# Feed-forward groups of two batches with two quads each, path loads of four chunks, and an earlier start of the filler matmuls

## What was changed

A feed-forward group becomes two batches of two quads, so that the four batch pairs of quads 1 and 2 come first (groups 0 to 3), and those of quads 0 and 3 after them. Tiles of one batch in two quads of a pair stand next to each other in X. PB holds one row for each batch pair, with the 512 tokens in order. The early path loads read four neighbouring chunks of one batch pair (`load_inner`) instead of one chunk of all four pairs, and each has 32 partitions of 4 pieces of 128 bytes, as before; `align` of group g waits for the four loads of its batch pair, where it waited for the eight of its quad. The loads of the two outer quads keep their form, and groups 4 and up wait for all 16 of them. The output is filled with the second bias by four transfers instead of seven. The 14 filler matmuls wait for a count of the backward pass that is reached when the entries of slot 3 are made (`WARM_SLOT = 4`), not for the marks of slots 2 to 9.

```diff
@@ -43,6 +43,7 @@
+WARM_SLOT = 4
@@ -168,8 +169,7 @@
-        PB = R[:, :, :].rearrange("p s w -> p (s w)").bitcast(bf16)[:, 0:NG * 4 * P].rearrange(
-            "p (g t w) -> p g t w", g=NG, t=4)
+        PB = R[:, :, :].rearrange("p s w -> p (s w)").bitcast(bf16)[:, 0:NQ * T].rearrange("p (q n) -> p q n", q=NQ)
@@ -221,7 +221,8 @@
-        path_in = [sem(f"path_in{k}") for k in range(QUADS)]
+        path_in = [sem(f"path_in{q}") for q in range(NQ)]
+        path_in_outer = [sem(f"path_in_outer{j}") for j in range(2)]
@@ -280,13 +281,18 @@
-            return B * QUAD_ORDER.index(k) + b
-        def quad_of(g):
-            return QUAD_ORDER[g // 2]
+            pair, j = divmod(QUAD_ORDER.index(k), 2)
+            return NU // 2 * pair + 2 * b + j
+        def quad_of(g, t):
+            return QUAD_ORDER[2 * (g // NQ) + t // 2]
         def batch_of(g, t):
-            return 4 * (g % 2) + t
+            return 2 * (g % NQ) + t % 2
+        def place_of(g, t):
+            return tile_of(quad_of(g, t), batch_of(g, t))
@@ -302,19 +308,29 @@
-        def load_path(queue, k, h, e, cc):
-            c = CQ * QUAD_ORDER[k] + cc
+        def load_inner(queue, q, h, e):
+            c = CQ
+            row, slot, step = (CH * h + c, c, 1) if e == 0 else (2 * CH + CH * h + CH - 1 - c, c + 1, -1)
+            src = bass.AP(path_dram[e], ((TW * q + row) * SLOTS + slot) * W,
+                          [[W, HR], [(step * SLOTS + 1) * W, 2 * CQ], [1, W]])
+            at = I * h + HR * e
+            dst = PB[at:at + HR, q, W * c:W * c + 2 * P].rearrange("i (c w) -> i c w", w=W)
+            queue.dma_start(dst, src).then_inc(path_in[q], 16)
+        def load_outer(queue, j, h, e, cc):
+            c = CQ * QUAD_ORDER[2 + j] + cc
             row, slot = (CH * h + c, c) if e == 0 else (2 * CH + CH * h + CH - 1 - c, c + 1)
             src = bass.AP(path_dram[e], (row * SLOTS + slot) * W, [[W, HR], [TW * SLOTS * W, NQ], [1, W]])
             at = I * h + HR * e
-            dst = PB[at:at + HR, 2 * k:2 * k + 2, :, :].rearrange("i g t w -> i (g t) w")[:, h:8:2, W * cc:W * cc + W]
-            queue.dma_start(dst, src).then_inc(path_in[k], 16)
+            queue.dma_start(PB[at:at + HR, :, W * c:W * c + W], src).then_inc(path_in_outer[j], 16)
...
-            queue.dma_start(X[:, tile_of(k, B // 2 * a):tile_of(k, B // 2 * a) + B // 2, :],
+            first = tile_of(k, B // 2 * a)
+            queue.dma_start(X[:, first:first + B - 1:2, :],
@@ -338,10 +354,10 @@
-            for g in range(NG - 1):
-                b = batch_of(g, 0)
-                sp.dma_start(tiles_out[:, b:b + 4, quad_of(g), :],
-                             b2_s[:, :].unsqueeze(1).to_broadcast([P, 4, D])).then_inc(prefilled, 16)
+            for place, quad in enumerate(QUAD_ORDER):
+                batches = B if place < 2 else B - 2
+                sp.dma_start(tiles_out[:, 0:batches, quad, :],
+                             b2_s[:, :].unsqueeze(1).to_broadcast([P, batches, D])).then_inc(prefilled, 16)
@@ -353,21 +369,20 @@
-            for k in range(2):
+            for q in range(NQ):
                 for h in range(2):
-                    for cc in range(CQ):
-                        load_path(sp, k, h, 0, cc)
+                    load_inner(sp, q, h, 0)
             for e in range(2):
                 sp.wait_ge(path_out[INNER + 1][e], 16)
-            for k in range(2, QUADS):
+            for j in range(2):
                 for h in range(2):
                     for e in range(2):
                         for cc in range(CQ):
-                            load_path(sp, k, h, e, cc)
+                            load_outer(sp, j, h, e, cc)
             g = NG - 1
             for t in range(4):
                 sp.wait_ge(res_ready, 4 * g + t + 1)
-                sp.dma_start(tiles_out[:, batch_of(g, t), quad_of(g), :], res[:, g % 2, t, :]).then_inc(last_stored, 16)
+                sp.dma_start(tiles_out[:, batch_of(g, t), quad_of(g, t), :], res[:, g % 2, t, :]).then_inc(last_stored, 16)
@@ -474,12 +489,12 @@
-            pool.wait_ge(prefilled, 16 * (NG - 1))
+            pool.wait_ge(prefilled, 16 * QUADS)
...
-                    nc.gpsimd.dma_start(tiles_out[:, b:b + 2, quad_of(g), :], res[:, g % 2, 2 * h:2 * h + 2, :],
+                    nc.gpsimd.dma_start(tiles_out[:, b:b + 2, quad_of(g, 2 * h), :], res[:, g % 2, 2 * h:2 * h + 2, :],
...
@@ -668,10 +683,9 @@
-            for k in range(2):
+            for q in range(NQ):
                 for h in range(2):
-                    for cc in range(CQ):
-                        load_path(act, k, h, 1, cc)
+                    load_inner(act, q, h, 1)
...
@@ -1030,7 +1044,7 @@
-                        nc.vector.bn_stats(stats2[:, t, :], X[:, t, :]).then_inc(dve_order, 1)
+                        nc.vector.bn_stats(stats2[:, t, :], X[:, place_of(g, h + 2 * j), :]).then_inc(dve_order, 1)
...
@@ -1066,15 +1080,13 @@
-                u0 = 4 * g + t0
+                first = place_of(g, t0)
...
-                    out=res[:, g % 2, t0:t1, :].rearrange("p j d -> p (j d)"),
-                    in0=bank67[h][:, t0 % 2:t0 % 2 + t1 - t0, :].rearrange("p j d -> p (j d)"),
-                    scalar=1.0 / (ACT_ONE * W_ONE),
-                    in1=X[:, u0:u0 + t1 - t0, :].rearrange("p j d -> p (j d)"),
+                    out=res[:, g % 2, t0:t1, :], in0=bank67[h][:, t0 % 2:t0 % 2 + t1 - t0, :],
+                    scalar=1.0 / (ACT_ONE * W_ONE), in1=X[:, first:first + 2 * (t1 - t0) - 1:2, :],
...
@@ -1272,7 +1284,11 @@
-                pe.wait_ge(path_in[g // 2], 16 * 8)
+                if g < NQ:
+                    pe.wait_ge(path_in[g], 16 * 4)
+                else:
+                    for pair in path_in_outer:
+                        pe.wait_ge(pair, 16 * 8)
@@ -1283,8 +1299,8 @@
-                        mm = nc.tensor.matmul(sums, PB[at:at + I, g, 2 * j + h, :],
-                                              third[at:at + I, batch_of(g, 2 * j) // 2, :], start=(part == 0 and not early),
+                        mm = nc.tensor.matmul(sums, PB[at:at + I, g % NQ, P * quad_of(g, 2 * j):P * quad_of(g, 2 * j) + P],
+                                              third[at:at + I, g % NQ, :], start=(part == 0 and not early),
@@ -1356,8 +1372,7 @@
-            pe.wait_ge(cells_done, 2)
+            pe.wait_ge(back_done, back_count(WARM_SLOT))
             def keep_warm(count):
                 for i in range(count):
```

More of the change, by code:

```diff
@@ L621, in copy_sums @@
                 for h in range(2):
-                    nc.scalar.activation(X[:, 2 * j + h, :], early_sum(0, j, h), ACT.Copy).then_inc(sums_copied[0], 1)
+                    nc.scalar.activation(X[:, 2 * h + j, :], early_sum(0, j, h), ACT.Copy).then_inc(sums_copied[0], 1)
             def copy_next():
@@ L626, in copy_next @@
                 for h in range(2):
-                    nc.scalar.activation(X[:, 4 + h:8:2, :], early_bank[h][:, :].rearrange("p (j d) -> p j d", j=2),
+                    nc.scalar.activation(X[:, 4 + 2 * h:6 + 2 * h, :], early_bank[h][:, :].rearrange("p (j d) -> p j d", j=2),
                                          ACT.Copy).then_inc(sums_copied[1], 1)
@@ L986, in add_row @@
                 v.wait_ge(aligned, 2 * (g + 1))
-                xv = X[:, 4 * g + h:4 * g + 4:2, :]
+                xv = X[:, 4 * g + 2 * h:4 * g + 2 * h + 2, :]
                 nc.vector.tensor_tensor(xv, bank23[h][:, :, :], xv, ALU.add).then_inc(x1_ready, 1)
@@ L1006, in quantise_half @@
                 for t in range(2 * j, 2 * j + 2):
-                    nc.vector.tensor_scalar(xq_int[:, 0, t, :], X[:, t, :], mv2[:, t, 0:1], rstd2[:, t:t + 1],
+                    nc.vector.tensor_scalar(xq_int[:, 0, t, :], X[:, place_of(0, t), :], mv2[:, t, 0:1], rstd2[:, t:t + 1],
                                             ALU.subtract, ALU.mult).then_inc(dve_order, 1)
@@ L1049, in quantise @@
                     u = 4 * g + t
-                    nc.vector.tensor_scalar(xq_int[:, g % 2, t, :], X[:, u, :], mv2[:, u, 0:1], rstd2[:, u:u + 1],
+                    nc.vector.tensor_scalar(xq_int[:, g % 2, t, :], X[:, place_of(g, t), :], mv2[:, u, 0:1], rstd2[:, u:u + 1],
                                             ALU.subtract, ALU.mult).then_inc(dve_order, 1)
@@ L1216, in place_tokens @@
                     if g == 0:
-                        nc.tensor.matmul(early_sum(g, t // 2, t % 2), ident[:, :], X[:, t, :], start=True, stop=False)
+                        nc.tensor.matmul(early_sum(g, t // 2, t % 2), ident[:, :], X[:, place_of(g, t), :], start=True, stop=False)
                     elif t < 2:
-                        nc.tensor.matmul(early_bank[t][:, :], ident[:, :], X[:, 4 + t:8:2, :], start=True, stop=False)
+                        nc.tensor.matmul(early_bank[t][:, :], ident[:, :], X[:, 4 + 2 * t:6 + 2 * t, :], start=True, stop=False)
             def turns(k, j0=0, j1=UL // 2):
```

## The program it belongs to

```python
x = x + align(ctx, layernorm(x))        # per batch
x = x + ffn(layernorm(x))

def align(small, large):                # 64 x 256 and 512 x 256
    D = pairwise_euclidean(small, large)
    R = dtw_cost(D)                     # R[i,j] = D[i,j] + min(R[i-1,j], R[i,j-1], R[i-1,j-1])
    i_idx, j_idx, valid = backtrack(R)  # from the last cell to the origin
    return zeros(512, 256).at[j_idx].add(small[i_idx] * valid)

def fixed_quant(x, frac):               # 8 bits
    return clip(round(x * 2**frac), -128, 127) / 2**frac

def quantized_linear(x, w, b):
    return fixed_quant(x, 4) @ fixed_quant(w, 6).T + fixed_quant(b, 6)

def ffn(x):                             # 256 -> 1024 -> 256
    h = relu(fixed_quant(quantized_linear(x, w1, b1), 4))
    return quantized_linear(h, w2, b2)
```

## The kernel as it stood

| | |
|---|---|
| median of 3 runs | 181.6 us (181.44 to 181.76) |
| profiled execution, its own time | 181.27 us |
| its span in the trace | 179.4 us |
| VectorE busy | 152.6 us, 85% of the span |
| TensorE matmul busy | 110.1 us, 61% |
| ScalarE busy | 105.2 us, 59% |
| chain that ended last, by engine | DVE 49%, PE 34%, POOL 6%, ACT 3%, issue 3%, DMA 2% |

### Profiler output for the unedited kernel

One profiled execution on the slowest core, in us unless ns is written; L12 is line 12 of the kernel. 1 busy time (PEld: TensorE's weight loads), 2 busy tenths in 40 slices (PEclk: granted clock), 3 DMA queues, 4 the chain that ended last, 5 costly groups with the idle time before them and its releaser, 6 DMA issues.

```text
span 179.4 us, 3483 instructions
## 1 busy us (share of the span) xinstructions
PE 110.1 (61%) x1109; PEld 76.4 (43%) x1109; DVE 152.6 (85%) x737; ACT 105.2 (59%) x195; POOL 40.4 (23%) x101
## 2 busy tenths in 40 slices
PE   6999970000167600000005979999999999999991
PEld 6799960000135300000001525665666666656671
DVE  4999968999999999999999279998899989895351
ACT  3777675799993000145050089877777786877710
POOL 7955895000000000000000000013041322222250
PEclk9999997555555895555555799999999999999999
DMA  5996008300059800020212421005463728192757
GB/s 150 354 351 208 4 11 353 135 0 0 2 200 339 285 0 0 0 74 1 73 68 79 64 33 26 0 0 62 58 64 53 81 44 96 25 114 15 105 61 177
DMA packets 19602, 16.88 MB, mean 94 GB/s; under 512 B 5760, under 2 KB 19200, under 8 KB 19456
## 3 DMA queue, kind: packets, MB, share of 16 engines
q1 hardware_dynamic: 14336, 12.69, 22.1%
q0 software_dynamic: 3808, 3.67, 17.5%
q10 hardware_dynamic: 1440, 0.30, 0.8%
HBM read 7.48 MB, written 9.18 MB: 93 GB/s over the span
## 4 chain that ended last, share of the span: by engine, by line
DVE 49%; PE 34%; POOL 6%; ACT 3%; issue 3%; DMA 2%; DVEq 0%; POOLq 0%; ACTq 0%
PE y L1346 13%; PE h L1327 8%; DVE Y L1105 6%; DVE R L873 6%; DVE stats L819 4%; PE t L1327 4%; DVE A L841 3%; DVE enter L1089 3%; PE h L1364 3%; DVE carry L861 3%; DVE bcarry L1088 3%; DVE M L862 3%; PE e L1286 3%; POOL lengths L461 3%; DMA S<-in_ctx_dram 2%
## 5 line engine op out<-in xcount | busy, mean ns | idle before, releaser
L482 POOL DMA_DIRECT2D out_dram<-E x14 | 17.0, 1217 | 127.8 <-DVE E L1073 127.8
L1346 PE MATMUL y<-w2T,XT 128*128 128x256 bf16 x256 | 37.7, 273 | 0.4 <-DVE XT L1063 0.4
L1346 PEld LDWEIGHTS y<-w2T,XT 128*128 128x128 bf16 x256 | 24.9, 98 | 14.7 <-DVE XT L1063 0.7
L1364 PE MATMUL h<-w1T 128*128 128x512 bf16 x21 | 7.2, 501 | 34.8 <-DVE XT L982 34.8
L653 ACT ACTIVATE h_int<-h,b_s 128x512 int16<-128x512 f32 x37 | 25.3, 686 | 4.9 <-PE h L1327 4.3
L1327 PE MATMUL h<-M,w1T 128*128 128x512 bf16 x74 | 21.9, 380 | 0.5 <-ACT M L646 0.4
L659 ACT ACTIVATE code<-Y,shifts 128x640 bf16<-128x640 bf16 x3 | 2.5, 830 | 29.6 <-DVE enter L1089 29.6
L1270 PE MATMUL t<-ident_bf,w_raw 128*128 128x128 bf16 x32 | 4.6, 312 | 24.5 <-ACT w_raw L587 22.9
L1063 DVE TENSOR_SCALAR XT<-h_int 128x1024 bf16<-128x1024 int16 x28 | 12.1, 440 | 8.6 <-ACT h_int L653 8.6
L1364 PEld LDWEIGHTS h<-w1T 128*128 128x128 bf16 x21 | 2.4, 123 | 39.3 <-DVE XT L982 35.7
L653 ACT ACTIVATE h_int<-t,b_s 128x512 int16<-128x512 f32 x19 | 13.0, 686 | 3.2 <-PE t L1327 3.0
(11 more groups left out here) (231 smaller groups left out, 290.2 us busy)
## 6 DMA issues: line engine op xcount, KB each, us to landing
X<-in_x_dram SPq DMA_DIRECT2D x8, 512.0 KB, 8.9
out_dram<-b_s SPq DMA_DIRECT2D x7, 512.0 KB, 5.6
out_dram<-E POOLq DMA_DIRECT2D x14, 256.0 KB, 4.5
w_raw<-in_L_ffn_w_dram SPq DMA_DIRECT2D x2, 1024.0 KB, 5.9
S<-in_ctx_dram SPq DMA_DIRECT2D x1, 512.0 KB, 4.0
out_dram<-E SPq DMA_DIRECT2D x4, 128.0 KB, 2.8
path_dram<-A SPq DMA_DIRECT2D x3, 160.0 KB, 1.8
path_dram<-XT SPq DMA_DIRECT2D x3, 160.0 KB, 1.9
```

The costliest lines, as they stand in the source:

```text
L482: nc.gpsimd.dma_start(tiles_out[:, b:b + 2, quad_of(g), :], res[:, g % 2, 2 * h:2 * h + 2, :], accum_op=ALU.add).then_inc(out_stored[g % 2 ...
L1346: mm = nc.tensor.matmul(bank67[t // 2][:, t % 2, :], hq[:, g % 2, n, t * P:t * P + P], w2T[:, n, :], start=(n == 0 and not bias), stop=(n ...
L1364: nc.tensor.matmul(bank01[1][:, :], w1T[:, 0, 0:P], w1T[:, 0, 0:512], start=True, stop=True)
```

## Expected

VectorE was taken to bound the time until the backward pass ends, then TensorE and VectorE alternately, the feed-forward mostly TensorE. 181.6 - 0.95 us for the earlier `align` gave 180.65, predicted as 180.7 us, range 179.9 to 181.6.

## Timing with the edit

Run time went down by 0.82%.

The changed kernel took 180.5 us (median; 179.93 to 180.89) against 181.6 us before (181.44 to 182.1). The ratio is 0.9918, with a 95% interval of 0.9898 to 0.9938: it is faster by about 1.1 us.

What follows compares the result with a forecast made beforehand.

Steps and rivals of the forecast that it cites:

- The load term: Ahead of group 0's `align`: two loads of each queue needed instead of four, so it starts about 0.95 us earlier.
- The second group: `align` of group 1: still needs four loads of each queue, starts near 101.5 us, costs nothing.
- The shift of the rest: Behind the first `align`: matmuls, bytes and tiles per group stay, so all moves forward as a whole, 0.95 us.
- The pause: Ahead of the first `align`: a new pause of about 0.9 us should not lower the granted clock of 1.0.
- strongest way to end slower: First groups: pause falls where the clock would rise, half clock some 4 us more, about 182.6 us; slower 0.12.
- The weak step: Before `align`, old kernel: 14 fillers run 5.32 us to 101.51, ending together with the loads, landed at 101.4.

## Review

### Why the prediction was right

The forecast was 180.7 us with a range of 179.9 to 181.6; 180.5 us was measured. The main cause of the gain is that the first group's `align` matmuls wait for two path loads of each queue instead of four, and so start about 1 us earlier (100.60 us of the span instead of 101.64); everything behind them moves forward as a whole, the last piece of the chain of waits from 175.89 to 174.88 us. The number that shows it: with the wait for four loads put back in the changed kernel, and enough filler matmuls to keep the granted clock up, `align` stood at 101.47 us again and the kernel took 181.52 us, against 180.61 us for the changed kernel with 16 fillers timed beside it (and 182.03 us for the kernel before, in that session). Point by point:

- The load term. The forecast said: ScalarE's queue issues a load each 0.47 us, a load lands 1.9 us after its issue, so `align` can start at 100.6 to 100.7 instead of 101.64, a gain of 0.95 us. Measured: 100.60 us, released by a path transfer as the trace names it, 1.04 us earlier. The Trainium skill ("DMA: Bandwidth & Descriptors", section "Anatomy of one DMA — SWDGE (gpsimd) path") gives a fixed cost of about 2.0 us for a transfer through GpSimd's path, most of it completion. These 16 KB loads were issued by SyncE and ScalarE; they landed in 1.7 to 2.0 us in the profiled execution before and up to 2.4 us in others, so the size is near, for another path than the page's.
- The second group. The forecast said that its `align` still needs four loads of each queue, starts near 101.5 us and costs nothing. It started at 101.42 us, after TensorE had waited 0.27 us for a path transfer, and the last piece came no later for it.
- The shift of the rest. The forecast said that matmuls, bytes and tiles per group stay and the rest moves with `align`. It did: from the first `align` to the last piece of the chain it is 74.25 us before and 74.28 us after. The new tile order, the strided reads and the four larger transfers of the second bias cost nothing that shows.
- The pause. The forecast said that about 0.9 us without matmuls should not lower the clock. The pause was 1.02 us and the clock stayed at 1.0; with two more fillers in it the ratio to the kernel before was 0.9932 (0.9908 to 0.9957) against 0.9918 (0.9898 to 0.9938), no gain. The margin is thinner than the forecast made it look: with the wait for four loads back and 14 fillers the pause was 1.99 us, and the clock fell to half for about 3.4 us from 101.9 us on, while `align` ran. The price was smaller than the forecast had it. Its strongest way to end slower put some 4 us at half clock, with the gain lost, at 182.6 us, about 2 us over the forecast; in this execution the half clock cost about 0.6 us (74.86 us from `align` to the last piece instead of 74.28).
- The weak step. The forecast treated the end of the fillers as a fixed time, 101.51 us, equal to the landing of the loads, so that neither part alone could gain. Early fillers alone indeed gained nothing (ratio 1.000, 0.9972 to 1.0028). But the new groups with late fillers took 181.13 us (ratio 0.9966, 0.9936 to 0.9996), about two fifths of the gain, with a wide interval. The 14 late fillers took 4.89 us in that profiled execution and 5.32 us in the kernel before, since the granted clock rose 3.5 us after their start in the one and 4.3 us in the other. So the gain of the new load order depends on when the clock rises while late fillers stand ahead. With the early start the fillers ended 1.02 us before the loads had landed. That the late fillers take the whole gain in other executions is likely, but no trace shows it.
- The early start has a second use that the forecast left out. With 10 late fillers in the changed kernel `align` followed the loads as closely (2.43 us after ScalarE's first load, against 2.40), yet its matmuls ran at half clock, the first sums were read after 0.86 us instead of 0.54, the last piece came 74.56 us after `align` instead of 74.28, and the kernel took 180.83 us (ratio 0.9944, 0.9915 to 0.9973). The loss shows in the trace; the intervals of the times overlap.

What stays open: the profiled pair differs by only 0.3 us in the span, as the last stores took 3.58 us to land at the end instead of 2.87. Six executions of other variants showed 2.7 to 3.3 us, one with the old groups (3.03) and five with the new, so nothing ties it to the change, but no run isolates it. And with the shorter load wait taken back and the clock kept up, the kernel was still 0.2% faster than before (ratio 0.9979, 0.996 to 0.9998), which no trace explains.

### What to carry to other kernels

Where a wait counts several transfers of one queue, look at how many of them the first consumer really needs: each one issued ahead costs its issue time (0.47 us here), and regrouping the work so that the first group needs half of them moves all that follows. Look for what else ends at the same time before crediting one part; here the fillers ended within 0.2 us of the loads; the load order alone brought about two fifths of the gain, the early fillers alone none. Filler matmuls should be begun so early that even with a late rise of the clock they end before the data is there, and enough of them should be there to leave only a short pause: about 1 us was harmless here and 2 us was not always. A trace in which everything behind one instruction takes the same time in all variants (74.2 to 74.3 us here) tells where the kernels differ and where they do not.

### What the runs showed of the hardware

The time at which the granted clock rises after TensorE becomes busy varied between executions of nearly the same code. Worked out from the averages of one-microsecond windows (0.50 before the rise, 1.00 after it), it was 4.3 us after the fillers' start in the kernel before, 4.0 in the changed one, 3.5 with the new groups and late fillers, 4.2 with the wait for four loads put back, 5.2 with the early fillers alone, and 5.7 with 10 late fillers, when `align` was already running. (The traces with 16 and 20 fillers lack the record of the first filler and are left out.) The same 14 matmuls of 512 columns therefore took 4.89, 5.16, 5.27, 5.32 and 5.74 us. The Trainium skill ("TensorE: Matmul & The Clock Gate", section "What's actually happening") says that the number of matmuls at half clock changes from run to run, and these traces agree.

The clock fell from 2.4 to 1.2 GHz after a pause of 1.99 us in one execution, and stayed up after pauses of 1.88, 1.02 and 0.89 us in others. The pauses of 1.99 and 1.88 us are nearly of one length: in the first the clock had risen about 1.0 us before the fillers ended, in the second 0.55 us. What decides between the two is not shown. The half clock of 3.4 us behind the first cost about 0.6 us of the kernel's time.

ScalarE's own issuing of loads is now as late as the sums. In the changed kernel the chain of waits (start us, us, what) goes through its queue:

```profile
101.00 0.45 ACTq L319
...
101.49 0.45 ACTq L319
...
101.98 0.02 ACTq L635
...
102.04 0.38 ACT X L637
```

ScalarE issues its eighth load until 101.94 us and copies the first sums only behind it, from 102.04 us, though their statistics ended at 101.90 us. With 16 fillers the chain went through the statistics instead. A still earlier `align` would thus gain little before some of these issues move to another queue; this is read from the chain and was not tried.
